# Split local projections, and cross attention in steps of three key tiles

### Which function is being tuned?

```python
# third part, each of DEPTH = 6 layers; HEADS = 16, DIM_HEAD = 64, WINDOW = 32
x = attn_layer(shift_tokens(x), Wqkv[i], q_scale[i], k_scale[i], Wo[i]) + x
x = ffn_layer(shift_tokens(x), ln_g[i], ln_b[i], W1[i], b1[i], W2[i], b2[i]) + x
# in attn_layer
qkv = x @ Wqkv                      # [1024, 128] @ [128, 3072]
q, k, v = jnp.split(qkv, 3, -1)
q = l2norm(q) * qs
k = l2norm(k) * ksc                 # then rotary, local attention, @ Wo
...
# fifth part; H = 16, DH = 64
q = (x @ Wq).reshape(b, n, H, DH)
k = (context @ Wk * SCALE).reshape(b, m, H, DH)
v = (context @ Wv).reshape(b, m, H, DH)
scores = jnp.einsum('bihd,bjhd->bhij', q, k)
attn = jax.nn.softmax(scores, axis=-1)
out = jnp.einsum('bhij,bjhd->bihd', attn, v).reshape(b, n, H * DH)
return out @ Wo + bo
```

### What does the change do?

Local stage: the fp32 projection matmul is replaced by three fp32r matmuls on split operands (high by high, high by low, low by high). The activations are split by VectorE, the weights by GpSimd, one third (`w_part`) at a time; each third has its own transfer. To make room, `gate`, `gate_2` and `xn` now lie in `probs` and `weights_n`, and `dev` and `dev_sq` are halved, with waits to match. The early rows of values stay fp32.

Cross attention: steps of three key tiles (17 a head in place of 26), nine buffers in place of six which begin anew in each head, and other places for the ring's items.

```diff
-    pairs = [range(j, min(j + 2, NT)) for j in range(0, NT, 2)]
-    NJ = len(pairs)
+    triples = [range(j, min(j + 3, NT)) for j in range(0, NT, 3)]
+    NJ = len(triples)
...
-    RING = 6
+    RING = 9
...
+            keys_at = dict(zip(order, (0, 1, 2, 3, 4, 5, 7, 8, 9, 11, 12, 13, 15)))
             if ends:
-                steps[4 if sums else 1][post] += [("U", 0, 0)]
+                steps[3 if sums else 1][post] += [("U", 0, 0)]
             if fills and sums:
                 steps[0][pre] += [("Q", 0, 0)]
-                for n, c in enumerate(order):
-                    steps[n if c >= OWN else 2 * c + 2][pre] += [("K", c, 0)]
-                maxima = [("M", c, m) for c in order for m in range(NTOK // 2)]
-                for j in range(1, NJ - 1):
-                    here = {4: 1, 6: 1}.get(j, 2) if j <= 6 else -(-len(maxima) // (NJ - 1 - j))
-                    for k in range(here):
-                        steps[j][mid if j == 4 or k >= 2 else post] += [maxima.pop(0)]
-                assert not maxima
+                for c, j in keys_at.items():
+                    steps[j][pre] += [("K", c, 0)]
+                    places = ((j, post), (j + 1, mid)) if c == order[-1] else ((j + 1, mid), (j + 1, post))
+                    for n, (at_step, k) in enumerate(places):
+                        steps[at_step][k] += [("M", c, 2 * n + m) for m in range(2)]
                 steps[NJ - 1][post] += [("T", 0, 0)]
             if ends:
-                steps[6 if sums else 4][post] += [("Y", 0, 0)]
+                steps[7 if sums else 4][post] += [("Y", 0, 0)]
...
-                at_step = min(v + 3, NCH + 1) if not sums else 2 * v + 3 if v < V_EARLY else 2 * (v - V_EARLY) + 5
+                if not sums:
+                    at_step = min(v + 3, NCH + 1)
+                else:
+                    at_step = (PER * v + PER - 1) // 3 + 2 if v < V_EARLY else (6, 10, 11)[v - V_EARLY]
...
-                return (self.e * NT + t) % RING
+                return t % RING
...
-                        weights(pairs[j][0])
...
+                    for n in scores[:3]:
+                        weights(n)
                     for it in pre:
-                        if it[1] != "Q" or not part.sums:
+                        if it[1] != "Q" or not scores:
                             fill(*it)
-                    if part.sums:
-                        for t in pairs[j][1:]:
-                            weights(t)
+                    for n in scores[3:]:
+                        weights(n)
```

```diff
-        w_qkv = s.sb("w_qkv", [P, 3 * LINNER])
+        w_part = s.sb("w_part", [P, LINNER])
...
+        w_hi = s.sb("w_hi", [P, 3 * LINNER], F32R)
+        w_lo = s.sb("w_lo", [P, 3 * LINNER], F32R)
+        xs_hi = s.sb("xs_hi", [P, WIN + T], F32R)
+        xs_lo = s.sb("xs_lo", [P, WIN + T], F32R)
...
-                    "shift_x": (8.886, 10.261,)}
+                    "shift_x": (8.886, 10.261,), "split_hi": (8.89, 10.262,), "split_lo": (8.895, 10.263,)}
...
-        pool_once = {"tables": (8.585,)}
+        pool_once = {"tables": (8.585,), "split_w": (8.2, 8.8, 9.1,)}
...
                     for h in range(2):
-                        last = pe.matmul(pr[:, h * BANK:(h + 1) * BANK], lhs,
-                                         w_qkv[:, off + h * BANK:off + (h + 1) * BANK], start=True, stop=True)
+                        mine = slice(off + h * BANK, off + (h + 1) * BANK)
+                        for n, (lhs, rhs) in enumerate(((xs_hi, w_hi), (xs_hi, w_lo), (xs_lo, w_hi))):
+                            last = pe.matmul(pr[:, h * BANK:(h + 1) * BANK], lhs[:, cols], rhs[:, mine],
+                                             start=(n == 0), stop=(n == 2))
...
+            def split_w(i, n):
+
+                mine = part_of["kqv"[n]]
+                pool.wait_ge(loaded["w_part"], i * 48 + (16 * n + 16))
+                pool.sem_inc(S["w_seen"], 1)
+                pool.tensor_copy(w_hi[:, mine], w_part[:]).then_inc(S["w_hi_done"], 1)
+                pool.wait_ge(S["w_hi_done"], i * 3 + (n + 1))
+                pool.tensor_tensor(w_lo[:, mine], w_part[:], w_hi[:, mine].bitcast(F32), ALU.subtract)\
+                    .then_inc(S["w_split"], 1)
...
+            split_w(0, 0)
             make_tables(0)
+            split_w(0, 1)
+            split_w(0, 2)
...
+                    elif kind == "split_hi":
+                        dve.wait_ge(S["xs_done"], i * 2 + (n + 3))
+                        dve.tensor_copy(xs_hi[:, WIN + lo:WIN + hi], xs[:, WIN + lo:WIN + hi])\
+                           .then_inc(S["x_hi_done"], 1)
+                    elif kind == "split_lo":
+                        dve.wait_ge(S["x_hi_done"], i * 2 + (n + 3))
+                        dve.tensor_tensor(xs_lo[:, WIN + lo:WIN + hi], xs[:, WIN + lo:WIN + hi],
+                                          xs_hi[:, WIN + lo:WIN + hi].bitcast(F32), ALU.subtract)\
+                           .then_inc(S["x_split"], 1)
```

More of the change, by code:

```diff
@@ L1165, in weigh @@
                         last = pe.matmul(acc[h * GROUP:(h + 1) * GROUP, :], v[0:size, t, e * GROUP:(e + 1) * GROUP],
-                                         p_full[0:size, (e * NT + t) % RING, cols(h)], start=(t == 0),
+                                         p_full[0:size, at_.buffer(t), cols(h)], start=(t == 0),
                                          stop=(t == NT - 1), skip_group_check=True)
@@ L1182, in body @@
                 for j, (pre, mid, post) in enumerate(part.steps):
-                    scores = [2 * t + h for t in pairs[j] for h in range(2)] if part.sums else []
+                    scores = [2 * t + h for t in triples[j] for h in range(2)] if part.sums else []
                     for it in pre:
@@ L1202, in body @@
                     if j == 0 and part.ends:
-                        for t in pairs[-1]:
+                        for t in triples[-1]:
                             weigh(t, prev, -NT)
@@ L1210, in body @@
                                        if part is not head_15 else (LOOPS + 1) * NV)
-                        if part is even and groups[V_EARLY][0] in pairs[j - 1]:
+                        if part is even and groups[V_EARLY][0] in triples[j - 1]:
                             pe.wait_ge(S["v_done"], at(at_.i, NV, 2 * NV))
-                        for t in pairs[j - 1]:
+                        for t in triples[j - 1]:
                             weigh(t, e, 0)
@@ L1254, in fill, with buffer_free @@
                            .then_inc(S["v_done"], 1)
-                def weights(t):
-                    size = tiles[t][1]
-                    if t >= RING or part is not head_0:
+                def buffer_free(t):
+                    if t >= RING:
                         act.wait_ge(S["pv_done"], at_.heads(NT, t - RING + 1))
-                        if t >= RING:
-                            act.wait_ge(S["sum_done"], at_.heads(N_SUM, max(1, t - RING)))
-                        elif t == RING - 1:
+                        act.wait_ge(S["sum_done"], at_.heads(N_SUM, max(1, t - RING)))
+                    elif part is not head_0:
+                        held = NT - 1 - (NT - 1 - t) % RING
+                        act.wait_ge(S["pv_done"], at_.heads(NT, held - NT + 1))
+                        if held == NT - 1:
@@ L1264, in weights @@
                             act.wait_ge(S["fold_done"], at_.heads(1, 0))
                         else:
[L1266 to L1271, removed]
+                            act.wait_ge(S["sum_done"], at_.heads(N_SUM, held - N_SUM))
@@ L1273, in body, with weights @@
+                def weights(n):
+                    t, h = divmod(n, 2)
+                    size = tiles[t][1]
+                    if h == 0:
+                        buffer_free(t)
+                    act.wait_ge(S["s_ps"], at_.heads(2 * NT, n + 1))
+                    act.activation(p_full[0:size, at_.buffer(t), cols(h)], sc[0:size, n % 3, :], ACT.Exp,
+                                   scale=GROUP ** -0.5).then_inc(S["exp_done"], 1)
                 for j, (pre, _, _) in enumerate(part.steps):
@@ L1274, in body @@
                     copies = []
-                    if part.sums:
-                        for it in pre:
-                            if it[1] == "Q":
-                                fill(*it)
-                        weights(pairs[j][0])
+                    scores = [2 * t + h for t in triples[j] for h in range(2)] if part.sums else []
                     for it in pre:
-                        if it[1] != "Q" or not part.sums:
+                        if it[1] == "Q" and scores:
                             fill(*it)
-                    if part.sums:
-                        for t in pairs[j][1:]:
-                            weights(t)
+                    for n in scores[:3]:
+                        weights(n)
@@ L1286, in body @@
+                    for it in pre:
+                        if it[1] != "Q" or not scores:
```

(97 more changed lines are left out.)

### What does the profiler show before the change?

How to read it: one execution, slowest core, us unless ns; L and a number is a source line. 1 busy time by engine, 2 the same in 40 slices (tenths; PEclk the granted TensorE clock), 3 DMA queues, 4 the chain that set the end, 5 groups by cost and what they waited for, 6 DMA issues and landing times. The chain is left out here.

```text
span 4609.2 us, 69033 instructions
## 1 busy us (share of the span) xinstructions
PE 4179.2 (91%) x21854; PEld 2109.9 (46%) x21854; DVE 2837.9 (62%) x3507; ACT 2441.1 (53%) x4394; POOL 2822.2 (61%) x1598
## 2 busy tenths in 40 slices
PE   6999698989898997897899999999999999999973
PEld 2333354545455454333445454454544545445431
DVE  4888586867768685785555555555555555555406
ACT  1466475656656572464555555555555555555530
POOL 0000485756657581001688888888888888888870
PEclk8899899999999998798999999999999999999986
DMA  0000000000000000001000000000000000000000
GB/s 17 3 3 2 38 15 12 15 12 19 7 22 4 24 1 4 7 1 33 2 2 1 5 1 3 3 2 3 1 3 3 3 3 1 3 3 1 1 0 10
DMA packets 18231, 34.16 MB, mean 7 GB/s; under 512 B 3692, under 2 KB 12525, under 8 KB 17022
## 3 DMA queue, kind: packets, MB, share of 16 engines
q1 hardware_dynamic: 17918, 29.98, 2.0%
HBM read 29.44 MB, written 0.52 MB: 7 GB/s over the span
## 5 line engine op out<-in xcount | busy, mean ns | idle before, releaser
L1320 POOL TENSOR_TENSOR xat_p_sum<-xat_p_sum,xat_p_full 128x1024 f32<-128x1024 f32 x768 | 1834.0, 2388 | 229.7 <-ACT xat_p_full L1270 193.3
L1361 DVE TENSOR_REDUCE xat_part<-xat_ring 128x2 f32<-128x1024 f32 (+1 forms) x815 | 934.2, 1182 | 549.3 <-PE xat_ring L1139 546.6
L1270 ACT ACTIVATE xat_p_full<-xat_sc 128x512 f32<-128x512 f32 (+1 forms) x1632 | 870.0, 593 | 726.7 <-PE xat_sc L1179 690.6
L1165 PE MATMUL xat_acc<-xat_p_full,xat_v 128*64 128x512 f32 (+1 forms) x3264 | 792.0, 605 | 0.0
L1178 PE MATMUL xat_sc<-xat_q_hh,xat_k_hl 128*128 128x512 f32 (+1 forms) x1632 | 775.9, 475 | 15.1 <-ACT xat_p_full L1270 13.8
L1179 PE MATMUL xat_sc<-xat_q_lm,xat_k_h 128*128 128x512 f32 (+1 forms) x1632 | 645.1, 395 | 0.0
L1178 PEld LDWEIGHTS xat_sc<-xat_q_hh,xat_k_hl 128*128 128x128 f32 (+1 forms) x1632 | 302.9, 186 | 300.8 <-issue 155.1
L2012 POOL TENSOR_TENSOR loc_weights_n<-loc_probs,loc_rinv 128x512 f32<-128x512 f32 (+1 forms) x384 | 322.8, 862 | 168.0 <-DVE loc_rinv L2142 167.9
L1996 POOL TENSOR_TENSOR loc_sind<-loc_qk,loc_tab 128x512 f32<-128x512 f32 x192 | 239.8, 1271 | 229.7 <-DVE loc_squares L2065 168.5
L1165 PEld LDWEIGHTS xat_acc<-xat_p_full,xat_v 128*64 128x64 f32 (+1 forms) x3264 | 197.1, 136 | 368.6 <-issue 289.8
L1662 PE MATMUL loc_pr<-loc_w_qkv,loc_xs 128*128 128x512 f32 x576 | 295.6, 638 | 56.4 <-DVE loc_cosd L2059 42.8
(11 more groups left out here) (407 smaller groups left out, 6687.8 us busy)
## 6 DMA issues: line engine op xcount, KB each, us to landing
loc_w_qkv<-in_L_ffn_w SPq DMA_DIRECT2D x6, 1536.0 KB, 6.3
loc_w_o<-in_L_ffn_wo SPq DMA_DIRECT2D x6, 512.0 KB, 3.5
xat_ctxT<-in_ctxT SPq DMA_DIRECT2D x12, 256.0 KB, 2.7
xat_w_qk<-in_L_xattn_wqk SPq DMA_DIRECT2D x16, 128.0 KB, 2.0
loc_w<-in_L_ffn_w SPq DMA_DIRECT2D x6, 341.0 KB, 3.1
loc_w<-in_L_ffn_w SPq DMA_DIRECT2D x6, 192.0 KB, 2.3
L_xattn_keys<-in_ctxT SPq DMA_DIRECT2D x4, 256.0 KB
loc_rope<-in_rope SPq DMA_DIRECT2D x1, 1024.0 KB
```

The lines of the kernel that those rows point to most:

```text
L1165: last = pe.matmul(acc[h * GROUP:(h + 1) * GROUP, :], v[0:size, t, e * GROUP:(e + 1) * GROUP], p_full[0:size, (e * NT + t) % RING, cols(h) ...
L1270: act.activation(p_full[0:size, at_.buffer(t), cols(h)], sc[0:size, n % 3, :], ACT.Exp, scale=GROUP ** -0.5).then_inc(S["exp_done"], 1)
L1320: pool.tensor_tensor(p_sum[:, e, :], first_in, p_full[:, at_.buffer(t), :], ALU.add)\
L1361: ins = dve.tensor_reduce(part[:, 2 * t:2 * t + 2, c], slot[:, :, 0:chunks[c][1]], AX.X, ALU.max)
```

### What were the times without the change?

| what | value |
|---|---|
| median of three runs | 4606.11 us (4601.73 to 4608.93) |
| profiled execution's own time, its span | 4611.06 us, 4609.2 us |
| TensorE busy, granted clock over the run | 4179.2 us (91%), 0.952 |
| VectorE, ScalarE, GpSimd busy | 62%, 53%, 61% |
| L1662 local projections, TensorE | 576 records, 295.6 us |
| L1986 local GpSimd add of 128x1024 | 2678 ns each |
| L1320 cross GpSimd add of exponentials, 128x1024 | 768 times, 2388 ns each |
| L1361 cross VectorE maxima | 815 times, 1182 ns each |
| L1270 cross ScalarE exponentials | 1632 times, 593 ns each |
| 575 to 2012 us: TensorE's L1662 waits on VectorE's cosine product | 32.6 us in 50 waits |
| 2350 to 4350 us: TensorE's waits on other engines | 16.3 us, of them 11.0 on L1366 |

### What was predicted before the run?

TensorE was taken to set the pace in both the local stage and the cross attention. The sum was 4606 - 20 (local stage) - 40 (cross attention) = 4546 us, between 4495 and 4592 us.

### What happened to the run time?

Run time went up by 0.74%.

The kernel after takes 4649.15 us (median of nine runs, 4622.67 to 4657.79) against 4608.93 us before (median of nine runs too, the first three of which gave the 4606.11 us of the table), a ratio of 1.0074 with a 95% interval of 1.0055 to 1.0093. It is slower, by some 34 us by that ratio and 40 us by the medians: a small loss, but clear of the noise. The profiled execution took 4642.65 us, with a span of 4640.8 us, and its granted clock over the run was 0.935 in place of 0.952.

What follows compares the result with a forecast made beforehand.

Steps and rivals of the forecast that it cites:

- the list of what the new order of ring items costs: Cross attention: set against the gains, a slot wait of the second maxima; net gain 2.5 us a head, 40 us.
- the slots behind a key chunk: Cross attention: second maxima wait for two ScalarE copies and a VectorE subtraction, up to 0.4 us in steps without values.
- slow case: Maxima's 0.7 us slot waits in thirteen key steps a head (+145 us), local stage gains nothing: 4695 us; slower 0.05.
- Fewer changes of kind: Cross attention: nine fewer rounds a head, three or four changes each at about 0.1 us, save 3 to 3.5 us.
- Nine buffers and GpSimd: Cross attention: GpSimd needs 7.2 us for three tiles against steps of 8 us or more, so nine buffers suffice.
- the product: Local stage: one projection product holds TensorE 1.48 us instead of 1.79, 0.31 us gained; 144 products, 45 us.
- the return: Local stage: of 45 us TensorE time 36 count; 10 and 6 us given back for splits; net 20 us.
- the wait on the cosine product: Local stage: TensorE already waits 32.6 us on VectorE's cosine product, so 36 of 45 us are counted.
- GpSimd's splits at the start: Local stage: three weight parts split ahead of the first rotation, six passes, some 13 us, 10 us counted.
- VectorE's splits: Local stage: two more VectorE passes before each layer's first product cost 6 us in all.
- Both gains: Net 20 us from the local stage and 40 us from the cross attention, giving 4546 us.

### Why was the prediction wrong?

The prediction was 4546 us, between 4495 and 4592 us, from a gain of 20 us in the local stage and 40 us in the cross attention. Measured were 4649.15 us, 0.74% above the kernel before.

**The cause.** The change moved U, the sum of exponentials whose reciprocal takes VectorE 3.36 us, from a place with no maximum behind it to the end of step 3, right ahead of two maxima. These share a ring of two slots with U. The second maximum waits for U's slot, 3.03 us in each of 14 heads, 42.4 us in all, and behind each wait TensorE's granted clock fell from 2.4 to 1.2 GHz for a while, which lost some 46 us more; behind six other waits it lost another 10. With U moved to a step without maxima and its sum Y moved behind it, all else kept, the kernel took 4550.56 us, 99 us less than the kernel with the change as made. With U alone moved ahead of two maxima, the kernel before went from 4608.59 to 4694.4 us. The first run shows that this is what the cross attention lost, the second that no other part of the change is needed for it.

**The step that failed** is the list of what the new order of ring items costs: for U it had no term, which put at nothing what cost 42.4 us of waiting and some 46 us of clock. The prediction followed the slots behind a key chunk (key copy, then two maxima) and allowed up to 0.4 us for each; those waits are real, and were 64 of at most 0.3 us, 13.7 us in all. It never followed the slot of U, though the diff moves U and the kernel before spaces it: there its 3.36 us were covered by scores, a value chunk and weighing. Its slow case, 0.7 us in thirteen key steps of a head, put the loss at the wrong item as well.

**Fewer changes of kind: right.** It was said that TensorE loses about 0.1 us whenever it changes from one kind of matmul to another, and that steps of three tiles, with nine fewer rounds of scores and weighing, give 2.5 us a head, 40 us in all. With U moved, the stretch from first to last score fell from 2238.4 us to 2196.8, by 41.6 us. Counted in the two traces (scores, weighing, maxima, keys, values and the rest as kinds), neighbouring matmuls are of different kinds some 1920 times in that stretch before and some 1500 times with U moved, so 420 changes fewer for 41.6 us: about 0.1 us each.

**Nine buffers and GpSimd: right inside the heads, missed at the end.** It was said that GpSimd's 7.2 us for three tiles fit into steps of 8 us. The adds kept their length (2385 against 2388 ns), and TensorE's wait for ScalarE's exponentials fell between first and last score from 13.8 us to 7.0. Behind the last score, which was in no term, TensorE's wait for GpSimd's sum grew from 12.8 to 18.2 us, and with the longer last weighing the matmul on that sum came 8 us later.

**The local stage: the product right, the return a little high.** A product was put at 1.48 us and takes 1.47 us instead of 1.79; with the local stage alone changed, TensorE was busy 44 us less over the projections. A net gain of 20 us was forecast, 15 us were measured (4593.72 against 4608.59 us), and 24 us in the stretch of projections itself. The forecast gave back 25 of its 45 us: 9 for the wait on the cosine product, 10 for GpSimd's splits at the start, 6 for VectorE's. The traces give back 19 us in the stretch, not all in the same places. VectorE's splits cost 6.0 us at the layer boundaries. TensorE waited 8.4 us for GpSimd's first splits, but at products where it had waited 7.2 us for the cosine product before, and the cosine wait as a whole fell from 42.8 to 36.2 us. Waits for normalised tiles and shifted scores, which had no term, grew by 9.6 us. The forecast's 13 us for six GpSimd passes is not what its own 2.4 us a pass gives, which is 14.4; apart from the first, slower pair a copy took 1.04 us and a subtraction 2.35.

**The clock** was in no term of the sum. In the kernel with the change it doubled the price of the idle time: a 3.0 us wait cost 6.4 us, the 3.4 us more being lost in the windows of lower clock behind it. The page "TensorE: Matmul & The Clock Gate" of the Trainium skill, in its section "HAM oscillation — how this bites in real kernels", says that a gap in TensorE's work can throw it back to half rate, and that the time then spent costs half of itself. The traces agree that it can: matmuls stood 0.43 us apart instead of 0.23, and behind each of the 14 waits the lowest window of 5 us was granted 0.50 to 0.66. It need not: in the kernel before with U moved ahead of the maxima, the clock stayed full behind two of 14 such waits.

Both gains together, with the collision gone, make 4550.56 us, 5 us from the forecast. That does not save it: the kernel asked about had the collision. The diff shows U ahead of two maxima in a ring of two slots, and the trace of the kernel before has the reciprocal at 3.36 us, so the wait could have been read from them. The closeness is in part luck. In the profiled executions that kernel reached its first projection 10 us earlier than the kernel before (511.7 against 521.8 us), and this start varies without the change too: with only U moved ahead of the maxima it was 506.1 us. The end behind the last score took 8 us that had no term.

### What carries over to other kernels?

When a change reorders the users of a small ring of buffers, follow every item through its slot, the rarest first: who reads it, for how long, and what takes the same slot next (in a ring of two slots, the item two places later). A long read (here a 3.36 us reciprocal) wants work behind it that needs no slot. In a stage where TensorE is busy 99% of the time at full clock, count an idle gap of 3 us at up to twice its length (the wait and the clock behind it came to 1.7 to 2.1 times the wait in the three kernels that had it), and look at the granted clock in windows of a few microseconds before looking for a broader cause.

### What did the runs show of the hardware?

The clock did not answer to every gap. In the kernel with the change, each of the 14 waits of 3.03 us behind U was followed by windows below full clock, 3.4 us lost behind 13 of them and 1.7 behind one. With the change's cross attention alone it was 13 of 14, and in the kernel before with U moved ahead of the maxima, where the waits are 3.14 us, 12 of 14. The six waits of 1.6 to 2.3 us at the end of a head are in every kernel. They were followed by a lower clock, with 1.7 us lost each time, six times in the kernel with the change, three times with its cross attention alone and three with its local stage alone, twice in the kernel before with U moved, once in the kernel after with U moved away, and never in the kernel before. Each count is from one profiled execution. Why the same wait counts in one and not in another was not tried. It makes some 10 us between two kernels with the same cross attention (56.3 and 46.0 us of lost clock from 2200 to 4400 us).

The sum over 5 us windows of what the clock fell short held as a rough price: 97 us of wait and clock for 90.4 us of time in one pair of traces, 78 for 77.6 in the other.
